# A two-layer causal attention kernel: the mask of the score maxima added by TensorE, maxima over two banks at a time, value products in one piece

**Profile.** One profiled execution on the slowest core, in us unless ns is written; L12 is line 12 of the kernel. 1 busy time (PEld: TensorE's weight loads), 2 busy tenths in 40 slices (PEclk: granted clock), 3 DMA queues, 4 the chain that ended last, 5 costly groups with the idle time before them and its releaser, 6 DMA issues.

```text
span 671.0 us, 14234 instructions
## 1 busy us (share of the span) xinstructions
PE 569.9 (85%) x5186; PEld 238.5 (36%) x5186; DVE 486.8 (73%) x1652; ACT 399.0 (59%) x913; POOL 247.0 (37%) x424
## 2 busy tenths in 40 slices
PE   4003799799999999999689999999679999999975
PEld 2001333233333443443223443443223444334334
DVE  3672988688888877878558877778558878888213
ACT  3010167467677668667456668668456667676851
POOL 6253484122212245585302245585302233212123
PEclk9555989799999999999979999999979999999995
DMA  8421222010101001120201011130201011100001
GB/s 178 122 96 72 61 61 72 28 47 2 46 10 40 14 34 33 47 80 30 82 13 71 13 62 33 62 91 26 82 18 71 10 64 34 68 8 2 3 1 31
DMA packets 17845, 32.15 MB, mean 48 GB/s; under 512 B 1744, under 2 KB 12656, under 8 KB 16048
## 3 DMA queue, kind: packets, MB, share of 16 engines
q1 hardware_dynamic: 16992, 30.41, 14.1%
q10 hardware_dynamic: 784, 0.84, 0.6%
HBM read 19.32 MB, written 7.34 MB: 40 GB/s over the span
## 4 chain that ended last, share of the span: by engine, by line
PE 69%; DMA 11%; DVE 8%; ACT 7%; SPq 2%; issue 2%; POOL 1%; ACTq 0%; DVEq 0%
PE bank L951 23%; PE bank L998 20%; PE bank L1006 15%; DMA qg<-top_partsT 5%; ACT probs L668 4%; PE bank L878 3%; PE bank L929 2%; DVE masked L848 2%; PE bank L872 2%; DMA rot<-rot 2%; PE bank L914 2%; DMA kg<-scratch_k 2%; DVE top_lo L853 2%; DMA scratch_q<-qk_parts 1%; ACT xn L595 1%
## 5 line engine op out<-in xcount | busy, mean ns | idle before, releaser
L668 ACT ACTIVATE probs<-bank 128x512 f32<-128x512 f32 (+3 forms) x768 | 337.8, 491 | 178.7 <-PE bank L998 176.1
L848 DVE CUSTOM_DVE_ANT_0 masked<-bank,causal 128x256 bf16<-128x256 f32 (+3 forms) x512 | 228.4, 485 | 99.5 <-PE bank L1006 97.8
L1006 PE MATMUL bank<-kg,qg 125*128 125x512 bf16 (+3 forms) x768 | 247.0, 335 | 48.9 <-DMA kg<-scratch_k 44.3
L998 PE MATMUL bank<-qg,kg 128*128 128x512 bf16 (+3 forms) x768 | 244.8, 334 | 27.5 <-DMA qg<-top_partsT 24.1
L951 PE MATMUL bank<-probs,vg 128*32 128x256 f32 (+3 forms) x3072 | 204.8, 339 | 3.4 <-ACT ctxT L638 1.1
L561 POOL TENSOR_SCALAR_AFFINE_SELECT probs<-probs 128x512 f32<-128x512 f32 x128 | 81.3, 635 | 289.6 <-ACT probs L668 289.6
L853 DVE TENSOR_REDUCE top_lo<-bank 128x1 f32<-128x512 f32 x256 | 163.5, 683 | 28.9 <-PE bank L1006 28.8
L998 PEld LDWEIGHTS bank<-qg,kg 128*128 128x128 bf16 x768 | 72.3, 98 | 166.3 <-ACT probs L668 105.9
L1006 PEld LDWEIGHTS bank<-kg,qg 125*128 125x128 bf16 x768 | 76.0, 99 | 90.4 <-issue 48.8
L951 PEld LDWEIGHTS bank<-probs,vg 128*32 128x32 f32 x3072 | 60.7, 108 | 126.6 <-issue 96.8
L848 DVE DVE_READ_ACCUMULATOR2_ANT top<- 128x1 f32 x512 | 41.6, 81 | 0.0
(11 more groups left out here) (65 smaller groups left out, 364.6 us busy)
## 6 DMA issues: line engine op xcount, KB each, us to landing
qg<-scratch_q SPq DMA_DIRECT2D x16, 576.0 KB
kg<-scratch_k SPq DMA_DIRECT2D x24, 192.0 KB
rot<-rot SPq DMA_DIRECT2D x32, 128.0 KB, 2.4
scratch_k<-qk_parts SPq DMA_DIRECT2D x8, 384.0 KB, 2.6
scratch_q<-qk_parts SPq DMA_DIRECT2D x8, 384.0 KB, 2.8
turn<-in_tables SPq DMA_DIRECT2D x4, 512.0 KB
qg<-top_partsT SPq DMA_DIRECT2D x128, 3.0 KB
kg<-scratch_k SPq DMA_DIRECT2D x24, 48.0 KB
```

The source lines that it names most:

```text
L668: nc.scalar.activation(probs[u % P_RING][:, j, 0:width(t)], bank[score_bank(e)[0]][:, 0:width(t)], ACT.Exp, scale=SCALE).then_inc(exp_done, 1)
L848: nc.vector.tensor_tensor_reduce(masked[:, m % M_RING, 0:w], bank[MAX_BANK + m % M_RING][:, 0:w], causal[:, CHUNK - w:CHUNK], 1.0, LOWEST, ...
L998: nc.tensor.matmul(bank[sbank][:, 0:w], kg[k][:, jk, P * kt:P * (kt + 1)], qg[k][:, j, q0:q0 + w], start=True, stop=True).then_inc(scores, 1)
L1006: nc.tensor.matmul(bank[MAX_BANK + m % M_RING][:, 0:mw], qg[k1][0:MAX_ROW, j, P * T:P * (T + 1)], kg[k1][0:MAX_ROW, jk, key:key + mw], sta ...
```

**Timings so far.**

- time, median of 3 runs: 673.91 us (673.19 to 679.66)
- span of the profiled execution: 671.0 us
- TensorE busy: 569.9 us (85%), 5186 matmuls
- VectorE busy: 486.8 us (73%)
- masked passes on VectorE (L848): 512, 228.4 us, and 41.6 us for the reads of their results
- plain reductions on VectorE (L853): 256, 163.5 us
- exponentials on ScalarE (L668): 768, 337.8 us; idle before them 178.7 us
- value products on TensorE (L951): 3072, 204.8 us
- ScalarE busy / GpSimd busy: 399.0 us / 247.0 us
- first maximum product waits for the first load (L1006): 44.3 us
- score product waits for the rows of the maxima (L998): 24.1 us in 3 waits, the longest 9.8 us
- TensorE busy in 100:240, 240:380, 380:520 us: 134.7, 128.4, 128.1 of 140 us
- VectorE busy in the same stretches: 115.5, 103.6, 106.8 of 140 us
- ScalarE busy in the same stretches: 94.9, 91.6, 93.2 of 140 us

**Reference program.**

```python
def attention(x, ...):                       # layer a; layer b divides by (sum + 1e-8)
    q, k, v = rotary(x @ Wq + bq), rotary(x @ Wk + bk), x @ Wv + bv
    scores = jnp.einsum('bhqd,bhkd->bhqk', q, k) / jnp.sqrt(jnp.float32(HD))
    scores = jnp.where(causal[None, None], scores, -jnp.inf)
    attn = jax.nn.softmax(scores, axis=-1)
    return jnp.einsum('bhqk,bhkd->bhqd', attn, v) ... @ Wo + bo

x = x + attention_a(layernorm(x))
x = x + ffn(layernorm(x))                    # x @ int4(kernel) + bias + (x @ a) @ b
x = x + attention_b(layernorm(x))
x = x + ffn(layernorm(x))
```

**Change tried.**

- The causal mask of the maxima is no longer added by VectorE. Where a product touches the diagonal, TensorE adds a second product of 128 columns to the same bank, the identity times a table of zeros and -3e38. VectorE then takes plain maxima.
- A maximum is taken over two banks at once: for the four upper query tiles over all keys of one head (up to 1024 columns, one result), for the four lower over two heads (two results). The ring of banks for the maxima has four banks, freed in pairs; the order of the tiles is another; the merging of two partial maxima goes.
- The value products of a step are four matmuls of the full width, at the end of the step, where they were two times four of half the width, one half after the second head and one at the end. The ring of exponentials has three places instead of four.
- The transposes of the maxima and of the contexts share the bank of the side work, which takes other steps. The copy of the transposed maxima moves from VectorE to ScalarE. The rows of the maxima of the next group are sent ahead of a group's load instead of behind it. In layer a, where nothing is added to the sum, its addition goes.

```diff
@@ -64,8 +41,8 @@
 
 BUFS = 3
 S_RING = 2
-M_RING = 3
-P_RING = 4
+M_RING = 4
+P_RING = 3
...
-MAX_STEPS = [(7, CHUNK, 4 * P, True), (4, 0, CHUNK, False), (5, 0, CHUNK, False), (6, 0, CHUNK, False),
-             (7, 0, CHUNK, False), (6, CHUNK, 3 * P, True), (5, CHUNK, 2 * P, True), (4, CHUNK, P, True),
-             (3, 0, 4 * P, True), (2, 0, 3 * P, True), (1, 0, 2 * P, True), (0, 0, P, True)]
+
+
+MAX_STEPS = [[(KT - 1 - t // 2, 2 * (t % 2) + j // 2, CHUNK * (j % 2), CHUNK if j % 2 == 0 else CHUNK - P * (t // 2))
+              for j in range(J)] for t in range(KT)]
+MAX_STEPS += [[(CT - 1 - t, j, 0, P * (CT - t)) for j in range(J)] for t in range(CT)]
+
+UNITS = 2
+PER_UNITS = UNITS * NSTEP
...
+def units_with(m):
+
+    return m // (J // UNITS) + 1
...
-    place_side(GPB * (_b + 1), 0, 1, _first, (0, 1, 5, 6), (10, 11, 12, 15))
-    place_side(GPB * (_b + 1), 0, 1, _second, (7, 8, 13, 14), (18, 19, 20, 22))
-    place_side(GPL + GPB * (_b + 1), 1, None, _first, (0, 1, 6, 8), ())
-    place_side(GPL + GPB * (_b + 1), 1, None, _second, (5, 7, 11, 12) if _b == 0 else (4, 5, 9, 10), ())
+    place_side(GPB * (_b + 1), 0, 1, _first, (0, 2, 6, 7), (12, 14, 16, 17))
+    place_side(GPB * (_b + 1), 0, 1, _second, (4, 5, 9, 11), (18, 19, 21, 23))
+    place_side(GPL + GPB * (_b + 1), 1, None, _first, (0, 2, 6, 7) if _b == 0 else (0, 1, 6, 8), ())
+    place_side(GPL + GPB * (_b + 1), 1, None, _second, (4, 5, 9, 11) if _b == 0 else (4, 5, 9, 10), ())
+
+
+PARTS_AT, CTX_AT = (8, 1), (10, 3)
...
-        causal = sb("causal", [P, CHUNK])
+        causal = sb("causal", [P, P], BF16)
...
-        top_lo = [sb(f"top_lo{k}", [P, KT, J]) for k in range(BUFS)]
-        masked = sb("masked", [P, M_RING, CHUNK], BF16)
...
-        bank = [ctx.enter_context(nc.psum_tensor(f"bank{i}", [P, CHUNK], F32)) for i in range(8)]
-        MAX_BANK, S_BANK, O_BANK, X_BANK, T_BANK = 0, M_RING, 5, 6, 7
-        assert S_RING == 2 and J % S_RING == 0
+        max_banks = ctx.enter_context(nc.psum_tensor("max_banks", [P, M_RING * CHUNK], F32))
+        bank = [max_banks[:, CHUNK * i:CHUNK * (i + 1)] for i in range(M_RING)]
+        bank += [ctx.enter_context(nc.psum_tensor(f"bank{i}", [P, CHUNK], F32)) for i in range(M_RING, 8)]
+        MAX_BANK, S_BANK, O_BANK, X_BANK = 0, M_RING, 6, 7
...
-                    if t == 2 and 0 <= N < GROUPS:
+                    if t == PARTS_AT[1] and 0 <= N < GROUPS:
                         send_max_rows(N, 0)
-                    if t == 8 and 0 <= N < GROUPS - 2:
+                    if t == PARTS_AT[0] and N + 1 < GROUPS:
+                        send_max_rows(N + 1, 1)
+                    if t == PARTS_AT[0] and 0 <= N < GROUPS - 2:
                         load(N + 2)
-                    if t == 9 and N + 1 < GROUPS:
-                        send_max_rows(N + 1, 1)
...
-                if c == 0:
-                    pool.wait_ge(max_done, PER * (G + 1))
-                else:
-                    pool.wait_ge(top_done, G + 1)
+                pool.wait_ge(max_done, G * PER_UNITS + UNITS * (NSTEP if c == 0 else KT))
...
+            def copy_parts(G, c):
+
+                act.wait_ge(parts_psum, halves(G, c))
+                if G > 0:
+
+                    act.wait_ge(max_rows[c], G * 16 * J)
+                nc.scalar.copy(top_partsT[c][:, :], bank[X_BANK][0:J * PARTS, 0:CHUNK // 2].bitcast(BF16)) \
+                    .then_inc(partsT_done, 1)
...
+                if SOFTMAX_EPS[l] > 0.0:
+                    with_eps = den[:, c, 0, :].rearrange("p (t j) -> p t j", t=CT)
+                    nc.vector.tensor_scalar(with_eps, sums, SOFTMAX_EPS[l], None, ALU.add).then_inc(den_done, 1)
+                    dve.wait_ge(den_done, E - 2 * GPL)
+                    sums = with_eps
+                nc.vector.reciprocal(inverse, sums).then_inc(inv_done, 1)
...
-                        copy_parts(N + 1, 1)
-                    for j in range(J):
-                        if N + 1 < GROUPS:
-
-                            T, key, w, diagonal = MAX_STEPS[t]
-                            m = (u + NSTEP) * J + j
-                            dst = (top if diagonal else top_lo)[(N + 1) % BUFS]
-                            dve.wait_ge(max_scores, m + 1)
-                            if diagonal:
-                                nc.vector.tensor_tensor_reduce(
-                                    masked[:, m % M_RING, 0:w], bank[MAX_BANK + m % M_RING][:, 0:w],
-                                    causal[:, CHUNK - w:CHUNK], 1.0, LOWEST, ALU.add, ALU.max,
-                                    dst[:, T, j:j + 1]).then_inc(max_done, 1)
+                    for q in range(J):
+                        if N + 1 < GROUPS and q < UNITS:
+
+                            m = (u + NSTEP) * J + 2 * q
+                            T, head, _key, w = MAX_STEPS[t][2 * q]
+                            at, to = CHUNK * (m % M_RING), top[(N + 1) % BUFS]
+                            dve.wait_ge(max_scores, m + 2)
+                            if t < KT:
+                                n = CHUNK + MAX_STEPS[t][2 * q + 1][3]
+                                nc.vector.tensor_reduce(to[:, T, head:head + 1], max_banks[:, at:at + n], AX.X,
+                                                        ALU.max).then_inc(max_done, 1)
                             else:
-                                nc.vector.tensor_reduce(dst[:, T, j:j + 1], bank[MAX_BANK + m % M_RING][:, 0:w], AX.X,
+                                pair = max_banks[:, at:at + 2 * CHUNK].rearrange("p (j n) -> p j n", j=2)
+                                nc.vector.tensor_reduce(to[:, T, head:head + 2], pair[:, :, 0:w], AX.X,
                                                         ALU.max).then_inc(max_done, 1)
-                        side(u, j)
-                    if N > 0 and t == (4 if N < GROUPS else 3):
+                        side(u, q)
+                        if N > 0 and t == 4 and N < GROUPS and q == 1:
+                            finish_ctx(N - 1, 0)
+                        if t == 11 and 0 <= N < GROUPS and q == 1:
+                            finish_ctx(N, 1)
+                    if t == 3 and N == GROUPS:
                         finish_ctx(N - 1, 0)
-                    if t == 7 and N + 1 < GROUPS:
-
-                        k = (N + 1) % BUFS
-                        dve.wait_ge(max_done, (N + 1) * PER + (t + 1) * J)
-                        nc.vector.tensor_tensor(top[k][:, CT:KT, :], top[k][:, CT:KT, :], top_lo[k][:, CT:KT, :], ALU.max) \
-                            .then_inc(top_done, 1)
-                    if t == 11 and 0 <= N < GROUPS:
-                        finish_ctx(N, 1)
...
-            def product(u, half):
+            def product(u):
 
 
                 G, t = divmod(u, NSTEP)
                 c, kt = STEPS[t]
-                w = width(t) // 2
-                q0, p0 = CHUNK - width(t) + half * w, half * w
+                w = width(t)
                 if t == 0:
                     pe.wait_ge(vg_ready, G + 1)
                 if t == C_STEPS[c][0] and u > 0:
@@ -948,11 +937,9 @@
                     pe.wait_ge(exp_done, (u + 1) * J)
                 for j in range(J):
                     jk = 0 if G < GPL else j
-                    ins = nc.tensor.matmul(bank[O_BANK][VW * j:VW * (j + 1), q0:q0 + w], vg[G % BUFS][:, kt, jk, :],
-                                           probs[u % P_RING][:, j, p0:p0 + w], start=(t == C_STEPS[c][0] and half == 0),
-                                           stop=(t == C_STEPS[c][-1] and half == 1))
-                if half == 1:
-                    ins.then_inc(pv_done, 1)
+                    ins = nc.tensor.matmul(bank[O_BANK][VW * j:VW * (j + 1), CHUNK - w:CHUNK], vg[G % BUFS][:, kt, jk, :],
+                                           probs[u % P_RING][:, j, 0:w], start=(t == C_STEPS[c][0]), stop=(t == C_STEPS[c][-1]))
+                ins.then_inc(pv_done, 1)
...
-                            T, key, mw, _diagonal = MAX_STEPS[t]
-                            m, jk = (u + NSTEP) * J + j, (0 if N + 1 < GPL else j)
+                            T, head, key, mw = MAX_STEPS[t][j]
+                            m, jk = (u + NSTEP) * J + j, (0 if N + 1 < GPL else head)
                             if m >= M_RING:
-                                pe.wait_ge(max_done, m - M_RING + 1)
-                            nc.tensor.matmul(bank[MAX_BANK + m % M_RING][:, 0:mw], qg[k1][0:MAX_ROW, j, P * T:P * (T + 1)],
-                                             kg[k1][0:MAX_ROW, jk, key:key + mw], start=True, stop=True).then_inc(max_scores, 1)
-                        if j % 2 == 1 and PV_LAG <= u < GROUPS * NSTEP + PV_LAG:
-                            product(u - PV_LAG, j // 2)
-                    for at, G, cc, transpose in ((1, N, 0, transpose_parts), (3, N - 1, 0, transpose_ctx),
-                                                 (8, N + 1, 1, transpose_parts), (10, N, 1, transpose_ctx)):
```

(93 more changed lines are left out.)

3 lines of the change are left out of this document (removed).

**Forecast.** The prediction took TensorE to bound the kernel between about 100 and 625 us. It summed 674 + 35 - 5 - 8 = 696 and took 694 us, range 660 to 712 us.

**After the run.** The changed kernel takes 876.8 us (median of 4 runs, 872.5 to 879.8), the one before 675.5 us in the same comparison: the ratio is 1.30, 95% interval 1.292 to 1.307. The profiled execution has a span of 878.1 us. TensorE is busy 608.9 us (before 569.9), VectorE 445.2 us (486.8), ScalarE 427.3 us (399.0). Of the 207 us by which the span grew, 168 are idle time of TensorE (269.2 us after, 101.1 before) and 39 are busy time.

A forecast was written before the change was run, and what follows sets the result against it.

The forecast's parts named there:

- the waits for rows at the layer changes: Waits for the maxima's rows behind a group's load at the two layer changes, claimed to stay about as they are.
- its case for the other side: Mask products fill exponential waits, rows precede the load; 44 us less 30 us, and 13 us of VectorE: 650 us; faster, 0.24.
- some 44 us of switching: Value products on TensorE: 192 halves fewer, each with some 0.23 us independent of width, give 44 us back.
- the 35 us forecast: Steps on TensorE: exponential waits and masks exceed the saved half by about 2.3 us a group, 35 us over fifteen.
- the 30 us of the prediction: Mask on TensorE: 512 added mask products of 128 columns at 0.06 us, 30 us.
- VectorE's relief: Less VectorE work on the maxima: about 5 us off the first pass and about 8 us of waits in the steady part.
- 8 us for waits in the steady part: Steady part: less VectorE work on the maxima takes out some waits, about 8 us.
- the sixth that the prediction estimated: VectorE's work on the maxima: a sixth less through masked passes, accumulator reads and two banks per reduction.
- the 5 forecast: First pass over the maxima, bounded by VectorE: shorter by about 5 us.

**Why the prediction was wrong.**

**What the measured outcome comes from.** The changed kernel takes 877 us instead of 675 mainly because the load of a group's queries and keys is issued too late. SyncE issues the entries of its program in order. Before, the order was the rows of the upper maxima of a group, the rows of its lower maxima, the load, and only then the rows of the next group. As nothing later held the load back, in most groups it went out 9 to 11 us after the group's start, over 21 us ahead of its end, and not at the step under which it is written. The change puts the sending of the next group's rows ahead of the load. That sending waits until those maxima have been taken, split, transposed and copied, in step 8 of a group's steps 0 to 11, and the load waits behind it: it is issued 4 to 7 us ahead of the group's end, and TensorE can go on 12 us (loads of layer a) or 17 to 19 us (layer b) after its issue. The next group needs it in its first step, for the maxima of the group after. TensorE stood still 14 times, for 141 us. With the two issues swapped back the changed kernel took 727.5 us, 149 us less; with the same late issue put into the kernel before, that one took 832.1 us (one run) instead of 672.6.

**The step that failed: the order of the rows and the load.** The prediction gave the new order of the rows and the load no term in its sum, took the waits for rows at the layer changes to stay as they are, and in its case for the other side counted the order as a gain. It looked only at the rows that had stood behind a load (24 us in three waits before), and not at a load that would stand behind the rows; that load cost 141 us of waits. The trace of before held what would have settled it: a load issued at 350.00 us in a group that runs from 338.8 to 372.1 us. Step 8 of that group, under which the load is written, began near 363 us.

**The wait costs more than its length.** While TensorE stood still the granted clock fell to 0.50, the 1.2 GHz level, and after the wait the first score and maximum products of 512 columns came at distances of 0.42 us instead of 0.22. In groups without side work the first step after such a wait took 3.8 to 4.7 us, and 2.35 us with the load put right, so some 2 us more, 28 us over 14 waits by that estimate. The Trainium skill, "TensorE: Matmul & The Clock Gate", in its part on the HAM clock gate, says that the array's clock is set by how busy TensorE has been recently; the trace agrees, 0.50 at the end of each long wait and 1.00 ahead of it.

**Why a load takes 12 to 17 us.** In the wait the DMA engines had a share of 0.19, which is 3 of 16, and moved 80 GB/s. A load of layer a (720 KB) held TensorE until 12 us after its issue and one of layer b (1152 KB) until 17.5 us: the 432 KB more in 5.6 us are 79 GB/s. The source of the load is repeated three times along its outermost axis. The Trainium skill, "DMA: Bandwidth & Descriptors", under "Rules for kernel authors", says that a leading broadcast of c copies confines a transfer to at most c engines; the share of 0.19 agrees, though no run here changed the repeat.

**The value products: the mechanism held.** The prediction said that the joined products save some 44 us of switching and that, with the masks, more than this is lost again, as the scores of a step share two banks and the third and fourth then wait for the first exponentials: a group becomes about 2.3 us longer, 35 us over fifteen groups. With the load put right, a plain group took 33.3 us against 31.0: 2.3 us, and over the six plain groups the difference was 1.3 to 2.3 us. With the joined products alone in the kernel before it took 32.5 us and the kernel 691.2 us instead of 672.3; the third score started 0.08 us after the end of the first exponential. With the halves put back into the changed kernel (load first) it took 722.0 us instead of 727.5. So joining does not gain here, it costs 5 to 19 us. With the masks' 4 to 10 us that is less than the 35 us forecast; the 2.3 us are at the upper end for plain groups. The Trainium skill, "TensorEngine Tiling (Array Packing)", under "Key Properties", says that a change of tiling mode drains TensorE; this agrees with the 0.23 us that each half had beside its columns, and no run here separated the drain from the rest.

**The mask on TensorE: mostly hidden.** 32 products a group at 0.058 us are 1.9 us, the 30 us of the prediction over sixteen groups. Taking them out of the changed kernel with the load first shortened a plain group by 0.7 us only, as most of them stand where TensorE waits for an exponential (these waits grew from 20.8 to 32.5 us), and the kernel from 727.5 to 723.7 us. With the value products in halves there is little waiting to hide in, and a plain group took 33.0 us against 31.0 in the kernel before, close to the full 1.9 us, though other parts of the change are in this figure too.

**VectorE's relief: did not appear.** The prediction gave 8 us for waits in the steady part. In the kernel before, TensorE's maximum products waited for VectorE for 3.6 us in all, so there was little to win. The passes over the maxima fell from 433.5 to 363.0 us in sum, the sixth that the prediction estimated, VectorE's busy time fell by 42 us, and no group became shorter. The first pass over the maxima, from the first maximum product to the first score, took 28.0 us before, 27.9 us in the changed kernel and 26.9 us with the load put right: 0 to 1 us of the 5 forecast.

**The side work: left out of the sum.** The prediction did not price the one bank for transposes and side work. This bank with the new steps of the side work, and nothing else, made the kernel before 16 us slower (688.4 us), 1.6 to 3.4 us in each group with side work and 2.6 and 4.3 us in the two where the later spill delays a load.

**What adds up and what stays open.** The order of the two issues cost 149 us. The 141 us of waits, less the 26 us of waits for rows that come back without them, plus 28 us of half clock by the estimate above, make 143. Of the 55 us that stay with the load put right, the joined products alone cost 19 us, the shared bank with its steps 16 us, the mask 4 to 10 us. Some 10 to 16 us are not assigned: in the five groups with side work the changed kernel with the load first needs 5 to 8 us more than the kernel before, where bank and joined products alone account for 1.6 to 3.4 and 1.4 to 1.8 us. Part of it can be seen in the traces. TensorE's waits for VectorE's reads of the context and of the value projection, which empty the shared bank, are over the whole kernel 21.8 us in the changed kernel with the load first, 14.8 us with the halves put back as well, 13.8 us with bank and steps alone, and 3.2 us before. And behind two of these waits, of 1.6 us each, the granted clock fell to 0.50 for some 3 us, where in these groups of the kernel before it stayed at 1.00. The copy of the transposed maxima, now on ScalarE (0.57 us, between exponentials on which scores wait), the moved additions on VectorE, the shorter ring of exponentials and the place of the value products behind the side work were not tried by themselves.

**What to carry to other kernels.**

In a queue that runs in order, an issue's time is set by the waits ahead of it in that program, not by the step under which it is written: look up in the trace when a prefetch is really issued and how long before its use, and keep it ahead of any transfer that waits for this iteration's results. When work is joined into a longer piece, ask what the shorter pieces covered: here half of the value products hid an exponential behind a ring of two banks. And sharing a buffer between two chains makes each wait for the other's reader, which shows only in the stretches where both are active.

**What the hardware showed that was not expected.**

A wait of 13 us on TensorE costs about 15: the granted clock falls to 0.50 in it, and the score and maximum products of 512 columns in the first step after it come 0.42 us apart instead of 0.22. The same was seen with the late load in the kernel before: the clock was 0.50 from 437 to 445 us in a wait of 14.4 us. It also fell in groups without such a long wait: in the changed kernel with the load put right and the mask left out it was 0.50 from 293.5 to 296.5 us, right behind a wait of 1.5 us for the shared bank, while with the mask the same wait, at 296 us, left it at 1.00. A load of 576 KB and three of 192 KB, which ran beside no other large transfer, took 17.5 us from its issue to the first product behind it, with 80 GB/s while it moved.
